# Angle reduction by TensorE in three of four attention blocks, and late layer norms in another order (macaron block, Trainium2)

**Profile.** One profiled execution on the slowest core, in us unless ns is written; L12 is line 12 of the kernel. 1 busy time (PEld: TensorE's weight loads), 2 busy tenths in 40 slices (PEclk: granted clock), 3 DMA queues, 4 the chain that ended last, 5 costly groups with the idle time before them and its releaser, 6 DMA issues.

```text
span 1138.7 us, 19208 instructions
## 1 busy us (share of the span) xinstructions
PE 818.5 (72%) x5196; PEld 677.5 (60%) x5197; DVE 834.0 (73%) x1976; ACT 466.1 (41%) x834; POOL 684.2 (60%) x787
## 2 busy tenths in 40 slices
PE   5479999997685983379638963603165699999990
PEld 4469999997344443234434433402144699999990
DVE  6766565564759999899989999898656755565653
ACT  4354444443356453624652465101132644444430
POOL 1136777763029873698859885989500167777740
PEclk9989999999795976589566966555565799999995
DMA  9101111111400000000000000000042011111116
GB/s 376 68 20 47 48 46 49 46 46 41 136 0 38 19 0 1 1 19 0 1 0 1 1 1 1 0 0 0 1 194 102 8 48 49 46 47 48 46 35 226
DMA packets 16502, 52.81 MB, mean 46 GB/s; under 512 B 5496, under 2 KB 5888, under 8 KB 15680
## 3 DMA queue, kind: packets, MB, share of 16 engines
q1 hardware_dynamic: 7360, 33.57, 7.8%
q0 software_dynamic: 9088, 18.63, 5.4%
HBM read 35.53 MB, written 16.65 MB: 46 GB/s over the span
## 4 chain that ended last, share of the span: by engine, by line
PE 46%; DVE 36%; POOL 6%; ACT 4%; issue 4%; DMA 2%; DVEq 0%; SPq 0%; POOLq 0%; ACTq 0%; PEldq 0%
PE gate_up_ps L554 23%; PE xt_eo_ps L564 11%; DVE gate_up_ps L1546 5%; DVE arena L1540 4%; DVE arena L1527 3%; DVE arena L1501 3%; DVE xt_eo_ps L1537 3%; PE turn L494 2%; DVE arena L1530 2%; PE turn L512 2%; PE turn L615 2%; DMA arena<-y_dram 2%; POOL arena L1723 2%; PE xt_eo_ps L541 1%; PE turn L486 1%
## 5 line engine op out<-in xcount | busy, mean ns | idle before, releaser
L554 PE MATMUL gate_up_ps<-arena 128*128 128x128 f32 x2272 | 280.1, 277 | 0.0
L554 PEld LDWEIGHTS gate_up_ps<-arena 128*128 128x128 f32 x2272 | 268.1, 194 | 0.0
L1672 POOL DMA_INDIRECT arena<-xn_dram,token_of x142 | 140.3, 988 | 171.7 <-DVE token_of L1263 127.4
L1681 POOL DMA_INDIRECT y_dram<-arena,dest_of x142 | 143.8, 1012 | 87.1 <-issue 53.9
L824 ACT ACTIVATE arena<-gate_up_ps 128x512 f32<-128x512 f32 x142 | 84.8, 597 | 167.6 <-PE gate_up_ps L554 167.6
L564 PE MATMUL xt_eo_ps<-arena 128*128 x1136 | 150.3, 276 | 1.3 <-DVE arena L1300 1.3
L564 PEld LDWEIGHTS xt_eo_ps<-arena 128*128 128x128 f32 x1136 | 138.3, 192 | 1.7 <-issue 1.7
L1291 DVE TENSOR_TENSOR arena<-arena,gate_up_ps 128x512 f32<-128x512 f32 x142 | 97.6, 687 | 52.5 <-ACT arena L824 32.5
L1307 DVE COPY arena<-arena 128x512 f32 x142 | 61.4, 433 | 79.9 <-issue 79.0
L1810 POOL TENSOR_TENSOR arena<-states,arena 128x512 f32<-128x512 f32 x64 | 81.0, 1266 | 54.8 <-DVE arena L1501 36.4
L830 ACT ACTIVATE arena<-arena 128x512 f32 x142 | 89.6, 631 | 58.1 <-PE gate_up_ps L554 56.8
(11 more groups left out here) (248 smaller groups left out, 1543.4 us busy)
## 6 DMA issues: line engine op xcount, KB each, us to landing
arena<-y_dram SPq DMA_DIRECT2D x14, 512.0 KB, 5.4
xn_dram<-arena SPq DMA_DIRECT2D x10, 512.0 KB, 9.8
arena<-gate_wt SPq DMA_DIRECT2D x2, 2048.0 KB, 10.1
arena<-up_wt SPq DMA_DIRECT2D x2, 2048.0 KB, 14.6
arena<-down_wt SPq DMA_DIRECT2D x2, 2048.0 KB, 19.3
arena<-xn_dram,token_of POOLq DMA_INDIRECT x142, 2.6
y_dram<-arena,dest_of POOLq DMA_INDIRECT x142, 2.3
X<-hidden SPq DMA_DIRECT2D x4, 512.0 KB, 6.1
```

The source lines that it names most:

```text
L554: last = pe.matmul(ps[:, k % 2, c * P:(c + 1) * P], weights[:, k % 2, c * P:(c + 1) * P], xsT[:, k % 2, :], start=True, stop=True)
L1672: pool.indirect_dma_start(out=rows[:, k, :], out_offset=None, in_=xn_dram, in_offset=bass.IndirectOffsetOnAxis(ap=token_of[:, j:j + 1], ax ...
L1681: pool.indirect_dma_start(out=y_dram, out_offset=bass.IndirectOffsetOnAxis(ap=dest_of[:, j:j + 1], axis=0), in_=eo[:, j % STORES, :], in_o ...
```

**Timings so far.**

| | us |
|---|---|
| median of 3 runs (lowest, highest) | 1143.37 (1141.78, 1144.66) |
| the profiled execution: its own time, its span | 1140.73, 1138.7 |
| busy over the span: TensorE / VectorE / ScalarE / GpSimd | 818.5 / 834.0 / 466.1 / 684.2 |
| busy from 400 to 460 us (60): TensorE / VectorE / ScalarE / GpSimd | 33.55 / 56.88 / 24.68 / 33.15 |
| busy from 520 to 580 us (60): TensorE / VectorE / ScalarE / GpSimd | 43.35 / 56.98 / 27.76 / 47.95 |

**Computes.**

```python
ctrl = hidden @ W_ctrl + b_ctrl            # hidden: layer-normed x
ug_in, ang_in, cand_in, q_in, k_in, v_in, a_in, be_in, og_in = parts
cos_a, sin_a = jnp.cos(ang_in), jnp.sin(ang_in)      # 64 pairs per step
def step(carry, x):
    vp = jnp.einsum('bpi,pij->bpj', vec.reshape(b, D // 2, 2), W_block)
    x1, x2 = (vp[..., 0], vp[..., 1])
    rot = jnp.stack([x1 * ca - x2 * sa, x1 * sa + x2 * ca], axis=-1).reshape(b, D)
    vec_new = u * rot + r * c
    pred = jnp.einsum('bhij,bhi->bhj', St, kt)
    S_new = at * St + bt * (kt[..., :, None] * (vt - pred)[..., None, :])
    read = jnp.einsum('bhij,bhi->bhj', S_new, qt)
...
return (jnp.concatenate([m, vread], axis=-1) @ W_out + b_out) * gate
```

**Patch.** In blocks 1 to 3 TensorE forms the reduced angle in a PSUM bank, as identity x angle minus two scaled identities x the rounded turns, after head row 5; VectorE only clips it, after chunk 14 (block 0's recurrence) or 18. ScalarE gives the bank back after the clip, and makes the absolute value of the angle that the cosine starts from (`fold`). For block 0, ScalarE takes the root of the later norms at head row 4, not 6, with a one-column sigmoid at row 6; VectorE makes the products of those norms before `first_spread`, not after it.

```diff
 # TensorE, stage
+                    if n and b == TURN_ROW:                      # TURN_ROW = 5
+                        pe.wait_ge(turns_in, 2 * (n + 1))
+                        pe.wait_ge(turn_free, U + u + 1)
+                        pe.matmul(bank(U + u), ident, ang, start=True, stop=False)
+                        for k in range(2):
+                            last = pe.matmul(bank(U + u), turn_w[:, k, :], cos_a, start=False, stop=(k == 1))
+                        last.then_inc(turned, 1)
+                        u += 1
 # ScalarE, stage
+                    if not first and b == TURN_ROW:
+                        act.wait_ge(ang_reduced, n + 1)
+                        act.sem_inc(turn_free, 1)
+                        u += 1
                     if first:
                         if b == 5:
                             sin_cos(0)
-                        if b == 6:
+                        if b == 4:
                             act.wait_ge(late_sums, 1)
                             act.activation(spreads[:, 0, B:], moments[:, B:, 1], ACT.Sqrt, bias=eps_ln).then_inc(late_std, 1)
+                        if b == 6:
+                            act.activation(q_ss[:, 0, 0:1], eps_norm, ACT.Sigmoid)
 # ScalarE, sin_cos and the new fold, called after query_squares()
+                if n:
+                    act.wait_ge(folded, n)
                 act.activation(sin_a, ang, ACT.Sin)
-                act.activation(cos_a, cos_a, ACT.Sin, bias=quarter).then_inc(sines_done, 1)
+                act.activation(cos_a, cos_a, ACT.Sin, bias=quarter, scale=-1.0 if n else 1.0).then_inc(sines_done, 1)
+            def fold(n):
+                act.wait_ge(ang_reduced, n + 1)
+                act.activation(cos_a, ang, ACT.Abs).then_inc(folded, 1)
 # VectorE, late_layernorms
-                first_spread()
                 dve.wait_ge(late_std, 1)
                 reciprocal_spreads(1, NB)
                 for n, to in rows_of:
                     ...
+                first_spread()
 # VectorE, angles and recurrence
                 if not first:
-                    dve.wait_ge(pairs_used, n)
+                    u = ring_of_stage(n) + TURN_USE
+                    dve.wait_ge(turned, u + 1)
+                    dve.tensor_scalar(ang, turn[:, u % 2, :], PI_DOWN, -PI_DOWN, ALU.min, ALU.max).then_inc(
+                        ang_reduced, 1)
+                    return
-            ANGLES_AT = 20
+            ANGLES_AT = (14, 18, 18, None)
-                    if c == ANGLES_AT and more:
+                    if c == ANGLES_AT[n]:
                         angles(n + 1)
 # GpSimd, once, ahead of the first experts
+            for k, turn_part in enumerate((TWO_PI_HI, TWO_PI_LO)):
+                pool.tensor_scalar(turn_w[:, k, :], ident, -float(turn_part), None, ALU.mult)
```

More of the change, by code:

```diff
@@ L108 @@
 PROJECT_USES = 11
-BLOCK_USES = STAGE_USES + PROJECT_USES
+TURN_ROW = 5
+TURN_USE = 2 + 8 + 5 + TURN_ROW + 1
+LATER_USES = STAGE_USES + 1
+BLOCK_USES = LATER_USES + PROJECT_USES
 PAIR_ORDER = (2, 0, 1, 3, 4)
@@ L115 @@
 RING_ATT = ROUTER_USES
-RING_ROUTER2 = RING_ATT + NB * BLOCK_USES
+RING_ROUTER2 = RING_ATT + NB * BLOCK_USES - 1
 def ring_of_stage(n):
@@ L124, in ring_of_project @@
 def ring_of_project(n):
-    return RING_ATT + STAGE_USES + n * BLOCK_USES + (STAGE_USES if n + 1 < NB else 0)
+    return RING_ATT + STAGE_USES + n * BLOCK_USES + (LATER_USES if n + 1 < NB else 0)
 def uses_of(k, bufs):
@@ L300, in macaron_kernel @@
         xn = sb("xn", [P, B, D])
+        turn_w = sb("turn_w", [P, 2, P])
         xnT = sb("xnT", [P, B, KT - 1 + P])
@@ L362, in macaron_kernel @@
         heads_in, k_squared, k_summed = sem("heads_in"), sem("k_squared"), sem("k_summed")
+        folded = sem("folded")
         halo_ready, pairs_used, vec_ready, vec_squared, chain_done = (
@@ L623, in stage @@
                         u += 1
+                    if n and b == TURN_ROW:
[5 more added lines that the diff above has]
+                        last.then_inc(turned, 1)
+                        assert u == TURN_USE
+                        u += 1
                 pe.wait_ge(ctrl_ready, CTRL * n + 2 * B)
@@ L652, in stage @@
                 u += 1
-                assert u == STAGE_USES
+                assert u == STAGE_USES + (n > 0)
             def project(n, U):
@@ L955, in stage @@
                     u += 1
-                assert u == STAGE_USES - 1
+                assert u == STAGE_USES - first
             def recurrence_side(n, row):
@@ L988, in lane_norms @@
             def lane_norms(n, U):
-                u = STAGE_USES - 1
+                u = STAGE_USES - (n == 0)
                 act.wait_ge(turned, U + u + 1)
@@ L1093, in attention @@
                         query_squares()
+                        fold(n + 1)
                         rotation_squares(n)
```

**After the run.** The kernel now needs 1.1% less time.

The changed kernel takes 1131.01 us (four runs, 1130.05 to 1131.93) against 1143.05 before (four runs): 12.0 us less, a ratio of 0.9894 (95% interval 0.9878 to 0.9909).

What follows compares the result with a forecast made beforehand. The attention stretch was taken as bound by VectorE's four serial recurrences, with GpSimd's rotation almost level where read sums begin. Gains of 6.5 + 4 = 10.5 us took 1143.4 to 1133 us, range 1127 to 1140.

Steps and rivals of the forecast that it cites:

- The products fit into the idle time: First block, before the spread: with the root two rows sooner, three normalising products fit VectorE's 12.36 us wait for the sines.
- 6.5 us of it booked: First block: gain from the products moved into the wait, booked at 6.5 us, not 9, as VectorE then awaits ScalarE.
- the lanes losing a table load: First block, behind the spread: VectorE waits for lanes and key squares from ScalarE, which lose a table load; no separate size.
- 1 us was counted: First block: with the products ahead of it, the spread comes about 1 us later.
- VectorE can come only about 1 us earlier before it waits for GpSimd, and a little more as the passes stop disturbing GpSimd: Block 1, first sum: first term ready at 548.5, sum starts 549.44, so only 0.9 us earlier, and somewhat more.
- 2 us booked for each of the two blocks: The two later blocks: three VectorE passes leave, 10.6 us in all, but only 2 us gained in each.
- Nothing more for block 0, as its late second states may take back what its passes give: First block's recurrence: no further gain booked, since late second states may take back what its own removed passes give.
- The way to slower, ScalarE holding the bank until the clip (1148 us): Three blocks: ScalarE stands still, delaying head rows, kept states, key roots some 4 to 5 us each beyond gain; slower 0.06.
- The sum: Whole kernel: 6.5 + 4 = 10.5 us gained, from 1143.4 to 1133 us.

Runs made afterwards that it cites:

- the turns alone: The changed kernel with the norms' part undone, so that only the turns by the tensor engine stand: 1137.78 us, ratio 0.995 to the kernel before.

**Why the prediction was right, point by point.**

The main cause: the gain has two parts that add. The later norms' products moved into VectorE's wait for the sines, which starts block 0's recurrence 5.3 us earlier; and three passes per block over the angle left VectorE, which shortens blocks 1 and 2 by 3.2 and 3.8 us. Most of the latter is as far as GpSimd's rotation lets VectorE come: 4.9 us of work left VectorE in block 1, and it now waits 3.08 us for GpSimd's first read term. With the first part alone (the norms' order changed, the passes left on VectorE) the last read sum, which ends VectorE's reads of the attention part, came 4.5 us earlier than before, with the second alone 7.3, with both 12.9; 1.1 us of this is more than the two alone add up to.

| from start to start of the recurrences, us | before | first part alone | second alone | changed |
|---|---|---|---|---|
| start of block 0 | 379.97 | 374.72 | 379.70 | 374.65 |
| block 0 | 117.22 | 117.88 | 116.39 | 116.09 |
| block 1 | 119.05 | 119.00 | 115.96 | 115.87 |
| block 2 | 119.64 | 119.31 | 116.03 | 115.84 |
| block 3, to its last read sum | 82.51 | 82.98 | 83.01 | 83.01 |
| last read sum at | 818.39 | 813.89 | 811.09 | 805.46 |

*The products fit into the idle time: right.* Three of them took 9.1 us (2.42 + 6.67) while GpSimd rotated, and 3.6 us in the wait.

*6.5 us of it booked: 5.3 measured.* It was right not to book the whole, since behind the spread VectorE waits for ScalarE's lanes; that wait is 2.52 us. The booking was 1.2 us too high (0.9 if the start is counted from VectorE's row at 317.61 and 317.91 us, from which the gain is 5.6). It counted on the lanes losing a table load, one of 1.28 us that stood right ahead of them; but they start at 338.25 us instead of 338.64, only 0.4 us earlier, since they then wait for TensorE's products. GpSimd's rotation of block 0 starts 1.8 us later, 336.36 against 334.60 us, where 1 us was counted. It makes this up without VectorE's products beside it: these two products of the rotation start 1.05 us earlier after the change (second fence) than before it.

```profile
349.26 3.96 POOL L1712 TENSOR_TENSOR arena<-arena 128x512 f32<-128x512 f32 x2
```

```profile
348.21 3.99 POOL L1743 TENSOR_TENSOR arena<-arena 128x512 f32<-128x512 f32 x2
```

So the later rotation costs little: with the norms' order changed alone, 4.5 of the 5.25 us by which block 0 starts earlier are left at the last read sum.

*VectorE can come only about 1 us earlier before it waits for GpSimd, and a little more as the passes stop disturbing GpSimd: right in kind.* In the changed kernel the time from the start of a rotation to the end of GpSimd's first term is the same 75.98 us in blocks 1, 2 and 3, and VectorE waits 3.08, 3.08 and 3.50 us at the first sum. Four sums added to VectorE ahead of the first read sum, 2.87 us in each of blocks 1 and 2, shrank these waits to 0.23 and 0.26 us and cost 2 us in all up to the last read sum, nearly all of it one VectorE operation of 128x8 per block that now ran beside a read term (1.18 us instead of 0.22); the same sums behind the first read sum cost 7.5 us. Block 3, whose recurrence never held the passes, shows the same limit: VectorE waited there for the first term before the change too, 2.35 us. So GpSimd bounds the front of these blocks, and VectorE what follows the first sum.

*2 us booked for each of the two blocks: mis-sized.* The whole change came to 3.2 and 3.8 us there. Split at the steps of the cycle from one rotation's start to the next:

| us, before to after | block 1 | block 2 |
|---|---|---|
| rotation's start to end of GpSimd's first term | 77.11 to 75.98 | 77.09 to 75.98 |
| first term to first sum | 0.93 to 0.11 | 2.08 to 0.10 |
| first sum to the next rotation's start | 40.47 to 39.78 | 40.47 to 39.59 |
| sum of the gains | 2.64 | 3.97 |

The first two lines, 1.95 and 3.09 us, are what the prediction spoke of; it read the wait in block 1 only, and block 2 had 1.1 us more to give. The rest comes behind the first sum, which the prediction took as unchanged. There the work of VectorE is the same, but meets GpSimd at other moments. Between the recurrences, before:

```profile
575.44 1.26 POOL L1810 TENSOR_TENSOR arena<-states,arena 128x512 f32<-128x512 f32 x1 [3.57 <-DVE arena L1501]
575.47 1.38 DVE L1379 TENSOR_TENSOR decay<-decay 128x127 f32<-128x127 f32 x1
```

and after:

```profile
567.08 0.29 DVE L1407 TENSOR_TENSOR decay<-decay 128x127 f32<-128x127 f32 x1
...
568.67 1.27 POOL L1841 TENSOR_TENSOR arena<-states,arena 128x512 f32<-128x512 f32 x1 [5.19 <-ACT arena L1104]
```

Before, GpSimd's term started 0.03 us ahead of VectorE's operation, which then took 1.38 us and ended 0.15 us after the term. After, GpSimd waits for states that ScalarE keeps later than VectorE reaches this place, and VectorE's operation takes 0.29. This holds in blocks 1 and 2 of all seven profiles: where VectorE's own read sum released the term last, the operation took 1.38 us (eight of eight), where ScalarE's kept states came last, 0.29 (six of six). Two things can make ScalarE the later one: VectorE is earlier, and ScalarE holds the PSUM bank of the turns until VectorE's clip, so that it takes the next head row 40.5 us after block 1's start instead of 37.7. How much each of the two does was not tested, nor that this is the whole of the rest.

The Trainium skill says in "SBUF — State Buffer", section "SBUF: two separate sides", that VectorE and GpSimd share a pair of ports under an exclusive lock, "not a bandwidth split": a GpSimd operation, or one of VectorE with two SBUF inputs or in a two-port mode, takes it for its whole length while the other "fully blocks". The rows agree: VectorE's operation, with two SBUF inputs, ended 0.15 us after GpSimd's, and the clip whose input lies in PSUM took 0.69 us in all three blocks.

*Nothing more for block 0, as its late second states may take back what its passes give: 1.1 us too low.* The passes that left, 0.69 + 0.69 + 0.69 us there, less what the clip from PSUM takes over the old one (0.69 against 0.43), are 1.8 us; 0.66 went into a read sum that waited for the second kept states (the copies of the state from which GpSimd makes its terms). So the fear was right, but took back a third of the gain and not all.

*The way to slower, ScalarE holding the bank until the clip (1148 us): it is there, and VectorE waits under 1 us for it.* The price named was 4 to 5 us per block beyond the gain, which would make 1155 to 1158 us; 1148 comes out only with 5 us per block and the gain taken off. In block 0's recurrence ScalarE stands still for 10.11 us and GpSimd waits 7.71 us for the second kept states:

```profile
406.62 0.60 ACT L1103 ACTIVATE states<-gate_up_ps 128x512 f32<-128x512 f32 x1 [10.11 <-DVE arena L1516]
...
424.54 1.27 POOL L1841 TENSOR_TENSOR arena<-states,arena 128x512 f32<-128x512 f32 x1 [7.71 <-ACT arena L1104]
...
426.18 0.75 DVE L1532 TENSOR_REDUCE arena<-arena 128x64 f32<-128x576 f32 x1 [0.66 <-POOL arena L1843]
```

VectorE has terms in store by then and loses 0.66 us. No key root came late.

*Was it the place and not the passes?* With the passes left on VectorE but moved to chunks 14 and 18, and the norms' part as changed, the stretch from block 0's recurrence to the last read sum took 443.64 us, against 439.17 with the passes after chunk 20 and 430.81 with TensorE doing them. In these profiles, one of each, the place alone loses.

*The sum.* 10.5 us were forecast. 12.9 are gained up to the last read sum: 5.3 + 1.1 + 3.2 + 3.8 - 0.5 in block 3. One term was 1.2 us too high and three were 4.1 us too low together; that the sum came within 2.4 us owes something to luck. The medians give 12.0; the profiled executions 8.8, since their last projections took 19.74 and 24.13 us at different granted clocks of TensorE. It isn't the change that sets this: with all of the change and the four added sums ahead of the first read sum it took 18.60 us, with the turns alone 24.12. What decides it was not found.

**What to carry to other kernels.**

Work behind a wait can be moved into the wait: look for the engine's longest idle time ahead of the work, and ask what the work was sharing its old place with. Where two engines run level, taking work off one gains only up to the other's next delivery; read the moment at which the delivery is ready, in every round, before booking the removed time. Reading an operand from PSUM rather than SBUF can be worth as much as the operation itself while GpSimd is busy: the clip took 1.38 and 1.16 us from SBUF in blocks 1 and 2, and 0.69 from PSUM, though it also stood two chunks earlier.

**What was not expected of the hardware.**

Four added sums of 2.87 us cost 3.9 and 3.8 us in two blocks behind the first read sum, and passes of 5.6 us took 7.2 at another place: the price of a VectorE operation on SBUF hangs on what GpSimd is doing at that moment, 0.43 us alone for a 128x512 clip and 2.47 beside a rotation. The last projection, the same instructions in both kernels, soon after some 25 us without a product, ran at a granted clock of 0.50 (1.2 GHz) in one profile and of 0.76 and 0.92 on average (partly 2.4 GHz) in the other, which is worth 4.4 us.
